# A batch's 32 inverse roots in one GpSimd power operation, in a two-layer decoder

## What was changed

One power operation of 32 columns takes the place of two of 16. It waits for the readers of both halves of the `rr` buffer, and the counts of the semaphore `A.rr` are halved wherever VectorE waits on it.

```diff
-            def rms_rsqrt(n, par, i):
+            def rms_rsqrt(n, par):
 
                 wait(pool, A.mse, n + 1)
-                wait(pool, A.qn if i == 0 else A.kn1, n - 1)
-                pool.tensor_tensor(out=rr[:, par, i * H:(i + 1) * H], in0=ms_eps[:, i * H:(i + 1) * H],
-                                   in1=minus_half[:, 0:H], op=ALU.pow).then_inc(A.rr, 1)
+                wait(pool, A.kn1, n - 1)
+                wait(pool, A.qn, n - 1)
+                pool.tensor_tensor(out=rr[:, par, :], in0=ms_eps[:, :], in1=minus_half[:, :], op=ALU.pow).then_inc(A.rr, 1)
@@ the body of GpSimd's loop; the four batches ahead of it likewise
-                    rms_rsqrt(b + 4, par, 0)
-                    rms_rsqrt(b + 4, par, 1)
+                    rms_rsqrt(b + 4, par)
@@ VectorE
             def rms_sum(n):
                 wait(dve, A.sq, n + 1)
-                wait(dve, A.rr, 2 * n)
+                wait(dve, A.rr, n)
             def query(n, par, four):
                 wait(dve, A.hs, n + 1)
-                wait(dve, A.rr, 2 * n + 1)
+                wait(dve, A.rr, n + 1)
             def key_1(n, par, four):
-                wait(dve, A.rr, 2 * n + 2)
+                wait(dve, A.rr, n + 1)
```

More of the change, by code:

```diff
@@ L861, in _ @@
             ln_rstd(pool, A, 1)
-            rms_rsqrt(0, 0, 0)
-            rms_rsqrt(0, 0, 1)
+            rms_rsqrt(0, 0)
             ln_rstd(pool, A, 2)
-            rms_rsqrt(1, 1, 0)
-            rms_rsqrt(1, 1, 1)
+            rms_rsqrt(1, 1)
             place_v(0, 0, 0)
             ln_rstd(pool, A, 3)
-            rms_rsqrt(2, 0, 0)
-            rms_rsqrt(2, 0, 1)
+            rms_rsqrt(2, 0)
             ln_rstd(pool, A, 4)
-            rms_rsqrt(3, 1, 0)
-            rms_rsqrt(3, 1, 1)
+            rms_rsqrt(3, 1)
             ln_rstd(pool, A, 5)
```

## The program it belongs to

```python
def _rms_norm(x, w):
    ms = jnp.mean(jnp.square(x), axis=-1, keepdims=True)
    return x * jax.lax.rsqrt(ms + EPS) * w
xh = x.reshape(b, t, H, HD).transpose(0, 2, 1, 3)          # H = 16, HD = 8
q_c = jnp.einsum('bhtl,dl->bhtd', jnp.einsum('bhtd,ld->bhtl', xh, W_DQ), W_UQ)
q_c_norm = _rms_norm(q_c, q_norm_w)
...
k_c_norm = _rms_norm(k_c, k_norm_w)
k_r = jnp.einsum('bhtd,rd->bhtr', xh, W_KR)
k = jnp.concatenate([k_c_norm, k_r], axis=-1)
scores = jnp.einsum('bhqd,bhkd->bhqk', q, k) * scale       # causal softmax, values, W_O
...
x = x + _L0_attn_ref(_layernorm(x, axis=-1), ...)
x = x + _L0_xattn_ref(_layernorm(x, axis=-1), ctx_1024, ...)
x = x + _L0_ffn_ref(...)                                   # a recurrence over the batches
x = x + _L1_attn_ref(...)                                  # relative attention
x = x + _L1_xattn_ref(...)                                 # per-position matrices
x = x + _L1_ffn_ref(...)                                   # routed experts
```

## Where the time went without the edit

| | before |
|---|---|
| median of 3 runs | 1322.66 us |
| profiled execution, its own time | 1322.74 us |
| profiled execution, span | 1320.9 us |
| TensorE busy | 1066.4 us (81%) |
| VectorE busy | 984.8 us (75%) |
| ScalarE busy | 801.8 us (61%) |
| GpSimd busy | 569.9 us (43%) |
| the 64 power operations of `rr` | 186.1 us busy, 2926 ns each |

### Profiler output for the unedited kernel

How to read it: one execution, slowest core, us unless ns; L and a number is a source line. 1 busy time by engine, 2 the same in 40 slices (tenths; PEclk the granted TensorE clock), 3 DMA queues, 4 the chain that set the end, 5 groups by cost and what they waited for, 6 DMA issues and landing times. The chain is left out here.

```text
span 1320.9 us, 39634 instructions
## 1 busy us (share of the span) xinstructions
PE 1066.4 (81%) x11991; PEld 699.1 (53%) x11991; DVE 984.8 (75%) x3582; ACT 801.8 (61%) x1649; POOL 569.9 (43%) x753
## 2 busy tenths in 40 slices
PE   2688888874888878886897788888887749999998
PEld 0455555542444444443784566566565526666665
DVE  2599999964777777775564589999998568888884
ACT  1499999972777777774232688888886322432331
POOL 4799999922222222220100466566566601121220
PEclk9999999995999999998898899999998778999999
DMA  7100000001000000000220698888887330000000
GB/s 218 21 3 2 0 0 0 1 2 55 11 2 0 0 0 0 0 1 14 60 60 17 173 236 234 236 233 233 232 236 188 105 120 0 17 9 8 8 9 16
DMA packets 170477, 91.25 MB, mean 69 GB/s; under 512 B 8922, under 2 KB 168804, under 8 KB 170132
## 3 DMA queue, kind: packets, MB, share of 16 engines
q1 hardware_dynamic: 169860, 88.05, 24.4%
q0 software_dynamic: 528, 2.10, 0.6%
HBM read 52.11 MB, written 38.01 MB: 68 GB/s over the span
## 5 line engine op out<-in xcount | busy, mean ns | idle before, releaser
L833 POOL TENSOR_TENSOR rr<-ms_eps,minus_half 128x16 f32<-128x16 f32 x64 | 186.1, 2926 | 19.7 <-DVE ms_eps L1047 19.5
L560 PE MATMUL psum<-identb,stacks 128*128 128x128 bf16 x1800 | 138.9, 225 | 46.1 <-DVE stacks L1200 12.9
L1190 DVE TENSOR_REDUCE rowmax<-psum 128x4 f32<-128x768 f32 x128 | 123.0, 961 | 57.3 <-PE psum L2170 57.2
L560 PEld LDWEIGHTS psum<-identb,stacks 128*128 128x128 bf16 x1800 | 111.8, 100 | 79.1 <-issue 35.2
L1394 DVE CUSTOM_DVE_ANT_0 summed<-psum,pos_score 128x128 f32<-128x128 f32 x512 | 117.7, 284 | 24.1 <-PE psum L2371 19.2
L1972 ACT ACTIVATE pos_rows<-psum 128x512 f32<-128x512 f32 x72 | 43.0, 597 | 143.0 <-PE psum L2555 140.6
L2413 PE MATMUL psum<-consts,summed 128*128 128x128 f32 x512 | 84.7, 290 | 43.3 <-DVE summed L1400 41.4
L1858 ACT ACTIVATE probsT<-psum 128x512 f32<-128x512 f32 x128 | 76.5, 598 | 58.5 <-PE psum L655 39.3
L894 POOL TENSOR_TENSOR rest<-staged,stacks 128x128 f32<-128x128 f32 x32 | 13.7, 427 | 207.7 <-ACT stacks L543 207.7
L384 POOL TENSOR_TENSOR rstd<-vareps,minus_half 128x4 f32 (+1 forms) x16 | 16.9, 1054 | 193.4 <-DVE vareps L375 169.7
L1400 DVE TENSOR_TENSOR summed<-summed,topmost 128x512 f32<-128x512 f32 x128 | 96.6, 755 | 3.4
(11 more groups left out here) (322 smaller groups left out, 2881.4 us busy)
## 6 DMA issues: line engine op xcount, KB each, us to landing
skew<-pos_rows SPq DMA_DIRECT2D x128, 258.0 KB, 3.7
pos_score<-skew SPq DMA_DIRECT2D x128, 256.0 KB, 4.0
X<-in_x_dram POOLq DMA_DIRECT2D x1, 2048.0 KB, 11.6
ctxT<-in_ctx_dram SPq DMA_DIRECT2D x1, 2048.0 KB, 10.6
yT<-in_ctx_dram SPq DMA_DIRECT2D x32, 64.0 KB, 1.8
ctxT<-in_ctx_dram SPq DMA_DIRECT2D x32, 64.0 KB, 1.8
out_dram<-X SPq DMA_DIRECT2D x8, 256.0 KB, 2.3
pos_rows<-in_ctx_dram SPq DMA_DIRECT2D x25, 64.0 KB, 1.9
```

The lines of the kernel that those rows point to most:

```text
L560: last = pe.transpose(turned[:, t, :], stacks[:, which, 2 * t:2 * t + 2, :].rearrange("s h k -> s (h k)"), identb[:, :])
L833: pool.tensor_tensor(out=rr[:, par, i * H:(i + 1) * H], in0=ms_eps[:, i * H:(i + 1) * H], in1=minus_half[:, 0:H], op=ALU.pow).then_inc(A.r ...
L1190: dve.tensor_reduce(rowmax[:, par, PT * r:PT * r + PT].rearrange("s (h b) -> s b h", b=2), B.max_space, AX.X, ALU.max, negate=True).then_i ...
```

## On the chip

About level: a run takes 0.21% more time than it did.

| | before | after |
|---|---|---|
| median, 20 runs each on the same chips | 1322.45 us | 1324.69 us |
| range of the runs | 1319.01 to 1326.25 us | 1321.94 to 1329.39 us |
| ratio after to before, 95% interval | | 1.0021 (1.0011 to 1.003) |
| profiled execution, its own time | 1322.74 us | 1327.6 us |
| profiled execution, span | 1320.9 us | 1325.8 us |

The kernel became slower: the medians lie 2.2 us apart, the ratio gives 2.8 us (0.0021 of 1322.45), and the interval is 1.5 to 4.0 us (0.0011 and 0.003 of 1322.45). The profiled execution of after is 2.9 us above its own median and the one of before 0.3 us above, so the 4.9 us between the two spans are not the size of the effect.

A forecast was written before the change was run, and what follows sets the result against it. VectorE, working back to back, was taken to set the first attention's batch time of about 7.5 us. The loop's saving counted zero and the fill +2.9: 1322.7 + 2.9 = 1325.6, less slack 1325.4 us, range 1323.4 to 1326.6.

The forecast's parts named there:

- The merged operation is cheaper, by column count: GpSimd, first attention: a column adds about 155 ns, so 32 columns take about 5.4 us against 5.86 us for two operations.
- The saving is worth nothing in the loop: First attention's loop: GpSimd saves 0.45 us a batch but only waits longer for VectorE, which sets the batch time; worth zero.
- The strongest rival: First attention's loop is a ring through GpSimd; 28 batches give back 0.42 us each, 11.8 less 2.9: 1313.8 us; faster 0.08.
- Batch 0: Pipeline fill: query starts at 31.0 us instead of 28.51, key at 33.2 instead of 31.32, so 1.9 us later.
- Batch 1: Pipeline fill: query near 41.7 us instead of 37.28, part hidden by VectorE's 2.02 us wait for ScalarE; next step +3.3 us.
- Batches 2 and 3: Pipeline fill: the sum at 51.09 us waits for both halves of the roots, so merging gives 0.4 us back: +2.9.
- Sum of the fill: Whole pipeline fill: +2.9 us, which VectorE without idle time can't regain in the loop; 1322.7 + 2.9 = 1325.6 us.
- Less a little slack: Whole kernel: a little slack takes the sum from 1325.6 to 1325.4 us.
- The size against the bound: Whole kernel: slower, just over the 0.2% bound, chance 0.50; within 0.2% 0.42; faster 0.08.

## Afterwards

### Why the forecast of slower was right, and where its sum was off

The cause, outright: in the fill of the pipeline, the batches worked on ahead of the loop, the query waits for its roots, and one operation of 32 columns delivers them after 5.44 us where the first half of two delivered them after 2.93. VectorE has no idle time behind the fill in which it could catch up, so the delay stays. With the merged operation in the four filling batches alone, the sums of batch 31 came 2.4 us later than before, an operation 235 us further on 2.5 us later, and the median was 1.5 us higher (ratio 1.0015, 1.0 to 1.003); with it in the loop alone the kernel took 1322.47 us against 1323.44 (0.9991, 0.9978 to 1.0005). The change as a whole measured +2.2 us in the medians.

**The merged operation is cheaper, by column count.** Forecast 5.4 us from a step of 155 ns for each column, measured 5.44. Right.

**The saving is worth nothing in the loop.** Right to within half a microsecond. VectorE was busy back to back (56.05 of 60 us from 150 to 210 us), and GpSimd already waited for its sums. The stretch from the sums of batch 4 to those of batch 31 took 205.17 and 205.20 us before (7.6 us a batch, where the forecast had 7.5) and 205.37, 205.17 and 205.20 us after (a third execution of before lost 1.2 us more to TensorE's low clock at batch 5), while GpSimd's wait ahead of its power operations, in the stretch from 60 to 240 us, rose from 10.1 to 22.7 us. With the merged operation in the loop alone the stretch took 205.60 us, 0.4 more. The strongest rival was that the loop is a ring through GpSimd and gives back 11.8 us (it counted 0.42 us a batch where the forecast's own saving was 0.45; either is far outside). It is refuted by that kernel, which was at most 2.9 us faster. GpSimd was near its limit all the same: four operations of 8 columns a batch took away all of its idle time and cost 3 us. VectorE did not wait for GpSimd there; one of its subtractions was stretched beside GpSimd's add, by 4.8 us in all from 60 to 240 us.

**Batch 0.** The query was forecast at 31.0 us and came at 31.04. The key was forecast 1.9 us late and was 1.46 late. The sum had kept the old wait of 0.94 us for ScalarE between the query and its next step. That wait was longer than the work it waited for because ScalarE was still copying the projection (28.71 to 29.30 us); a query that comes later finds ScalarE free, and the wait shrank to 0.59. So this term of the sum, the time from query to key, was 0.4 us too large: a number taken over from a schedule that the change itself shifts.

**Batch 1.** Forecast +3.3 us for the step behind the query, measured 2.56: the 0.4 us of batch 0 again, and 0.35 us for the same reason, since the 1.23 us from query to next step became 0.88. That the earlier wait of 2.02 us hides a part was right.

**Batches 2 and 3.** Forecast 0.4 us back, measured 0.34 (from +2.55 to +2.21): right. Sum of the fill: +2.9 forecast, +2.2 measured, because of the two terms of batches 0 and 1. The median of 1324.69 us lies 0.7 us below the 1325.4 forecast; that this is the same number is partly luck, since the forecast had already taken 0.2 us off, started from a median 0.2 us higher (1322.66 against 1322.45), and the measured change is only known to lie between 1.5 and 4.0 us.

**Less a little slack.** The 0.2 us allowed for it were a guess. In the traced executions 1.1 us of the delay vanished at batch 4, but not by slack: TensorE ran the projection of batch 4 in 1.12 us instead of 2.08. The unchanged kernel does so too in some executions (sums of batch 4 at 60.14 and 60.16 us, but 59.05 in a third execution). Whoever compared only the first two traces would have found a delay of 1.2 us at batch 4 (61.30 against 60.14) and put the missing half down to the change.

**The size against the bound.** The forecast gave slower by over 0.2% an even chance, and the ratio is 1.0021 with an interval on both sides of 1.002. That the change loses is settled; that it loses more than 0.2% is not.

What was tried to keep the best of both, halves in the first two batches and merged afterwards, took 1322.7 us against 1323.44 (0.9993, 0.998 to 1.0006): the loss is gone, and no gain can be measured. Two halves with a layer norm's root between them, and a second buffer for the sums, brought the sums of batch 4 1.45 us earlier, of which 0.19 were left at batch 31, and the same time as before within the interval (0.9986 to 1.0015). Some 0.4 us of what was lost went to a slower clock of TensorE in batch 5; the cause of the rest is open.

### What to carry to other kernels

Joining two operations saves their fixed cost (here 0.42 us of 5.86), but it also delays the first result until the second is done (here by 2.5 us). In this loop, where the roots are made an iteration ahead of their use, the delay cost next to nothing, and the saving was worth nothing either, since GpSimd only waited longer. In the fill of the pipeline the delay counts where the engine behind waits for the first half (1.5 us from batch 0, 1.1 more from batch 1), and the saving counts where it waits for both (0.3 us back by batch 3). So decide the two apart, and when you carry a delay along a chain, do not take over the old waits: the engine waited for may have been busy with something that is done by then.

### What the runs showed of the hardware

**TensorE's clock in the fill is a matter of the execution.** The projection of batch 4, a pair of passes, took 2.07 to 2.08 us at the low level (1.2 GHz) and 1.12 to 1.13 at the high one (2.4 GHz), in the same program, with starts 0.14 us apart (52.84 and 52.70), after equal idle time ahead of them (0.37 us, and 1.52 ahead of the transpose before them). Times between the two, 1.20 and 1.43 us, were seen too. The clock moved back behind it: in the change's trace the granted clock reads 0.50 to 0.54 from 56 to 66 us, of which the first stretches:

```profile
54.00:56.00 2.00, 1.36 (x4) 1.00 0.04 8
56.00:58.00 2.00, 1.77 (x25) 0.54 0.00 0
58.00:60.00 2.00, 1.03 (x8) 0.50 0.00 0
```

Its columns are the stretch, its length, TensorE's busy time with its instructions, the granted clock, and the DMA share and rate. Ahead of 54 us the column reads 1.00 as well, though passes take 1.04 us there as at the low level: this early in a trace the durations are the better witness. The Trainium skill, "TensorE: Matmul & The Clock Gate", Part 1, says that the point at which the clock rises differs from run to run of one kernel; the rows here agree.

**VectorE's subtraction ends just behind GpSimd's add when the add started first.** The kernel has two subtractions of 128x128 on VectorE that normally take 0.29 us, and an add of 0.45 us on GpSimd. Where they meet shifts with the length of the power operations. The change, VectorE and then GpSimd:

```profile
97.57 0.58 DVE L553 TENSOR_TENSOR stacks<-rest,stacks 128x128 bf16<-128x128 f32 x1 [0.17 <-DVE stacks L551]
...
97.55 0.45 POOL L838 TENSOR_TENSOR X<-X,attn 128x128 f32 x1
```

With four power operations of 8 columns a batch it happens in nearly every batch:

```profile
81.73 0.45 POOL L847 TENSOR_TENSOR X<-X,attn 128x128 f32<-128x128 f32 x1
81.75 0.57 DVE L553 TENSOR_TENSOR stacks<-rest,stacks 128x128 bf16<-128x128 f32 x1
```

In that kernel the subtraction took 0.57 to 0.58 us in the 16 batches in which the add had started 0.02 to 0.03 us before it, 0.43 us in the 8 in which the add had started 0.23 to 0.27 us before it, and 0.29 us in the two in which the add started 0.09 to 0.10 us later. In the 24 stretched ones it ended 0.14 to 0.15 us behind the add. In the change's first trace the add starts 0.03 to 0.25 us behind this subtraction in 18 batches, and it keeps its 0.29 us in all of them. A cast was stretched the same way once (73.76 us, 0.58, the add at 73.73). The kernel before has such a meeting once (subtraction at 264.17 us, 0.57; add at 264.14, 0.46), the change in each of its three traces once (97.57, 97.36 and 97.37 us). The Trainium skill, "SBUF — State Buffer", in the section "SBUF: two separate sides", says that GpSimd and some VectorE operations, those with two SBUF inputs among them, share one pair of ports that only one of them holds at a time. The rows agree in kind; that the ports are the cause was not isolated in a run of its own.

Over the loop the change makes of this a shift and not a loss: from 60 to 240 us the casts went from a mean of 296 to 317 ns, and the other subtraction from 307 to 282. With the merged operation in the loop alone the casts took 334 ns, and batches 4 to 31 lasted 205.60 us instead of 205.17; that the casts are what made the difference is not shown.
